# One-hot of the destinations by four scalar comparisons instead of one of two tensors

## The diff under test

The one instruction that compared a row 0..124, broadcast over four edges, with four columns of destinations, broadcast over 125, becomes four instructions. Each compares the row with one column, taken as a scalar for each partition. The last of them signals the semaphore. Layout, types, ring and order stay.

```diff
             def prepare(i, u):
                 st = 4 * i + u
                 dve.wait_ge(s_product, st + 1)
-                dve.tensor_tensor(oh[:, u, :, :], iota_row[0:P, :].unsqueeze(1).to_broadcast([P, G, P]),
-                                  dstB[:, bass.ds(st, 1), :].rearrange("p o j -> p (o j)").unsqueeze(2).to_broadcast([P, G, P]),
-                                  ALU.is_equal).then_inc(s_onehot, 1)
+                for j in range(G):
+                    one_hot_j = dve.tensor_scalar(oh[:, u, j, :], iota_row[0:P, :], dstB[:, bass.ds(st, 1), j], None, ALU.is_equal)
+                one_hot_j.then_inc(s_onehot, 1)
```

## The program it belongs to

```python
ealpha = jnp.exp(alpha - amax[dst])
denom = jax.ops.segment_sum(ealpha, dst, num_segments=n)
attn = ealpha / denom[dst]
out = jax.ops.segment_sum(attn[..., None] * v, dst, num_segments=n)
```

## The kernel as it stood

| what | value |
|---|---|
| median of 3 runs | 3636.46 us (3636.33 to 3637.85) |
| the profiled execution's own time | 3632.67 us |
| its span | 3630.9 us |
| VectorE busy over the span | 2440.5 us (67%) |
| GpSimd busy over the span | 2335.1 us (64%) |
| TensorE busy over the span | 2392.4 us (66%) |
| L471 GpSimd product, 224 | 335.1 us, mean 1532 ns |
| L1188 VectorE comparison, 224 | 301.9 us, mean 1348 ns |
| 2860 to 3130 us, busy: GpSimd, VectorE, TensorE | 270.00, 270.00, 208.41 us |

### One profiled run, no edit

One profiled execution on the slowest core, in us unless ns is written; L12 is line 12 of the kernel. 1 busy time (PEld: TensorE's weight loads), 2 busy tenths in 40 slices (PEclk: granted clock), 3 DMA queues, 4 the chain that ended last, 5 costly groups with the idle time before them and its releaser, 6 DMA issues.

```text
span 3630.9 us, 65303 instructions
## 1 busy us (share of the span) xinstructions
PE 2392.4 (66%) x13359; PEld 1760.6 (48%) x13359; DVE 2440.5 (67%) x6228; ACT 1106.2 (30%) x2332; POOL 2335.1 (64%) x1849
## 2 busy tenths in 40 slices
PE   4666666676666666666666666666302777688995
PEld 2555555555554455555555555544202666534442
DVE  5677777777777777777776777776477999812013
ACT  1344444444444444444444444444200000011010
POOL 3688888888888888888888888888101999500000
PEclk7788888888888888888888888888755999888997
DMA  3233333333333333333333333333301666433431
GB/s 74 70 80 80 82 80 79 82 81 79 83 81 78 83 81 78 83 81 82 80 80 82 81 79 83 81 78 82 52 11 43 185 185 186 125 142 151 166 146 46
DMA packets 494930, 333.88 MB, mean 92 GB/s; under 512 B 354063, under 2 KB 417348, under 8 KB 492500
## 3 DMA queue, kind: packets, MB, share of 16 engines
q1 hardware_dynamic: 317348, 169.58, 17.4%
q0 software_dynamic: 103232, 80.71, 10.3%
q10 hardware_dynamic: 74304, 82.94, 7.5%
HBM read 221.40 MB, written 109.82 MB: 91 GB/s over the span
## 4 chain that ended last, share of the span: by engine, by line
POOL 36%; issue 21%; PE 19%; DVE 10%; DMA 6%; ACT 2%; DVEq 2%; another core or an unknown queue 2%; ACTq 1%; SPq 1%; POOLq 0%
POOL qg L451 20%; POOL xg L444 16%; PE bank L857 9%; PE bank L819 5%; DMA qg<-q_table,idx_slot 4%; DMA xg<-in_x_dram,idx_slot 2%; DVE bufP L1197 2%; DVEq L1200 1%; PE bank L752 1%; PE bank L731 1%; SPq L294 1%; DVE bufR L1175 1%; DVE bufR L1173 1%; DVE bufR L1149 1%
## 5 line engine op out<-in xcount | busy, mean ns | idle before, releaser
L444 POOL DMA_INDIRECT xg<-in_x_dram,idx_slot x800 | 975.6, 1220 | 300.5 <-issue 225.6
L451 POOL DMA_INDIRECT qg<-q_table,idx_slot x800 | 1008.4, 1261 | 243.8 <-issue 243.5
L752 PE MATMUL bank<-W2c,bufA 128*125 128x192 f32 x1600 | 501.7, 402 | 438.3 <-DVE alpha_em L1041 438.3
L1048 DVE TENSOR_SCALAR bufR<-iota_pair,pairA 125x500 bf16<-125x500 f16 x1600 | 686.1, 429 | 0.0
L752 PEld LDWEIGHTS bank<-W2c,bufA 128*125 128x125 f32 x1600 | 299.5, 233 | 531.9 <-DVE alpha_em L1041 269.8
L763 PE MATMUL bank<-bufR 125*125 125x500 bf16 x1600 | 489.5, 439 | 94.1 <-ACT bufR L509 91.3
L471 POOL TENSOR_TENSOR bufA<-bufR,alpha_em 125x544 f32<-125x544 f32 x224 | 335.1, 1532 | 241.7 <-issue 239.5
L1039 DVE TENSOR_TENSOR kt<-kt,qg 125x256 f32<-125x256 f32 x200 | 86.3, 432 | 557.0 <-DMA qg<-q_table,idx_slot 557.0
L1047 DVE TENSOR_SCALAR bufR<-iota_p,loA 125x125 bf16<-125x125 bf16 x1600 | 433.7, 271 | 0.0
L754 PE MATMUL bank<-Wlv,bufA 128*125 128x128 f32 x1600 | 425.7, 355 | 0.0
L763 PEld LDWEIGHTS bank<-bufR 125*125 125x125 bf16 x1600 | 228.9, 158 | 284.8 <-ACT bufR L509 197.2
(11 more groups left out here) (215 smaller groups left out, 3075.3 us busy)
## 6 DMA issues: line engine op xcount, KB each, us to landing
v_table<-bufA SPq DMA_DIRECT2D x200, 272.0 KB, 2.3
adj<-bufR ACTq DMA_DIRECT2D x402, 125.0 KB
bufR<-v_table ACTq DMA_DIRECT2D x112, 272.0 KB, 3.0
bufR<-v_table SPq DMA_DIRECT2D x112, 272.0 KB, 3.0
alpha_em<-adj SPq DMA_DIRECT2D x9, 3125.0 KB, 10.0
bufA<-adj SPq DMA_DIRECT2D x9, 3125.0 KB, 10.9
xg<-in_x_dram,idx_slot POOLq DMA_INDIRECT x800
qg<-q_table,idx_slot POOLq DMA_INDIRECT x800, 2.9
```

What stands on the lines that cost most here:

```text
L444: pool.indirect_dma_start(xg[:, q * G + j, :], None, x, bass.IndirectOffsetOnAxis(ap=idx_slot[:, q, j:j + 1], axis=0)).then_inc(s_x_rows[q ...
L451: pool.indirect_dma_start(qg[:, q * G + j, :], None, q_table, bass.IndirectOffsetOnAxis(ap=idx_slot[:, q, G + j:G + j + 1], axis=0)).then_ ...
L752: pe.matmul(pair_bank(j // 2)[:, j % 2, 0:DK + D], lhsT=hidT[:, q, e], rhs=W2c[:, :], start=True, stop=True)
L1048: m = dve.tensor_scalar(ohp[:, k, j, :], iota_pair[0:P, :], pairA[:, bass.ds(n, 1), j], None, ALU.is_equal)
```

## Forecast, written ahead of the run

GpSimd bounded the weighted sums at 1.51 us a step; VectorE would become the limit at 0.70 + 0.2 + about 0.85 = 1.75 us, adding 54 us over 224 steps. Forecast 3688 us, range 3595 to 3740.

## On the chip

Run time went up by 1.7%.

The kernel became slower: 3685.59 us median of six runs (3678.80 to 3728.67) against 3636.39 (3635.14 to 3640.35). The ratio is 1.0167, 95% interval 1.0109 to 1.0224. The profiled execution took 3678.8 us with a span of 3677.0, 46.1 us longer than the span before.

A forecast was written before the change was run, and what follows sets the result against it.

The forecast's parts named there:

- What bounds the kernel before: Weighted sums: GpSimd's product bounds the step; comparison and product shut each other out, 1.11 plus 0.40, 1.51 us a step.
- the shared way: Weighted sums: path to SBUF from which comparison and product shut each other out; four scalar comparisons need it too, 0.64–0.77 us.
- The sum: Weighted sums: VectorE's comparisons 0.70, addition 0.2, blocked time about 0.85; 1.75 us a step, 54 us added over 224 steps.
- the blocked part: Weighted sums: a comparison stands blocked during most of one GpSimd product, about 0.85 us a step.
- the prediction's other side: Weighted sums: comparisons leave GpSimd alone, product 1.11, step about 1.25 us, 3578 us; faster by over 0.2% had 0.25.
- the likely case: Weighted sums: VectorE becomes the limit, 1.75 us a step, 54 us added; slower by over 0.2% had 0.68.

## Afterwards

### Why the prediction was right, and where one step of it failed

**The main cause.** A comparison that reads the row 0..124 from SBUF and GpSimd's product shut each other out. With the one comparison of two tensors GpSimd set the step, its product of 1.11 us and 0.40 us of waiting, 1.51 us. With four comparisons of the scalar form the product keeps its 1.11 us and VectorE waits: a group of four starts soon after a product has started, ends some 0.67 us after that product's end, and the step becomes 1.71 us on average. The number that shows it: in the changed kernel without the reading of the step's block number (every addition made to block 0), the row moved from SBUF to PSUM took the time from 3680.22 to 3574.93 us and the longest comparison from 1215 to 351 ns. Leaving out the block number alone had only taken the changed kernel from 3685.59 to 3680.22 us, well within its spread of 49.9 us.

It is the splitting that costs, not the form: the scalar form as one instruction over all four edges (three of them compared with the wrong column) took 3603.11 us, less than the 3634.98 of the kernel before. Undisturbed, one such instruction takes 0.46 us and the group of four 0.85.

**What bounds the kernel before.** The prediction said that the one comparison and the product shut each other out, 1.11 plus 0.40 us a step. With the comparison's row moved to PSUM and nothing else changed, the kernel before went from 3634.98 to 3577.27 us, comparison 679 ns instead of 1372, product 1111 instead of 1542. That point holds.

The Trainium skill, page "SBUF — State Buffer", section "Who interferes with whom", says that a VectorE instruction with two SBUF inputs, or one in a 2-port performance mode, contends with a GpSimd instruction that reads SBUF, and that one with at most one SBUF input outside those modes does not. The traces here agree: 1542 and 1111 ns for the product beside a comparison of two SBUF tensors and beside one that reads PSUM.

**That the scalar form needs the shared way too.** The prediction took this from the loop over the edges, where such comparisons on 16-bit types take half of what the two-tensor form took in float32, and are sometimes stretched. It holds: in the changed kernel a comparison took 268 ns at least and 1200 at most, and with the row in PSUM none took more than 351. In float32 the gain is smaller: 500 elements in one instruction took 464 ns at least, against 665 in the two-tensor form.

**The sum.** The prediction put a step at 1.75 us: 0.70 for the four comparisons, 0.2 for the addition, and 0.85 during which a comparison stands blocked. In the changed kernel's timeline from 2961.30 to 2964.66 us two groups start 0.84 and 0.92 us before the product beside them ends, each ends 0.67 after it, and the next group starts 0.13 later: steps of 1.64 and 1.72 us. So the blocked part has the size forecast, and the other two are a little shorter. That the average of the whole stretch, 1.71, came nearer to 1.75 is luck: from 2861 to 3159 us the step was 1.69, and early steps, where two products fell into one group, took 1.98 and raised the average. The added time was put at 54 us and was 49.2 by the medians. With 54 us the 3636.46 before become 3690, not the 3688 that was forecast, and with the changed kernel's spread the nearness of 3688 to 3685.59 says little.

**The step that failed** is the prediction's other side. It said that if the comparisons left GpSimd alone, the step would be 1.25 us, "that of four unblocked comparisons with the addition", and the kernel 3578 us. Its own terms for these, 0.70 and 0.2, make 0.90, so no sum stands behind the 1.25. Made to leave GpSimd alone by the row in PSUM, the changed kernel took 3663.53 us, 1.64 us a step. The prediction counted VectorE's instructions and not the queue that hands them out: a register load of 0.30 us, 0.19 us more of register work, and an address calculation for each comparison, all in order. While a comparison stands blocked, this work is done meanwhile, so in the changed kernel it costs nothing that shows (3680.22 without the load); once the blocking is gone it is the limit. Only with both gone did a step of 1.24 us appear, and that it is so near to 1.25 is luck: comparisons that read PSUM took 0.26 us each from start to start, where the prediction had 0.16 to 0.19. What four comparisons at that pace would cost beside an undisturbed product, no run here shows. The forecast of the likely case was not touched by this.

### What to carry to other kernels

Where VectorE and GpSimd work side by side, look for instructions that run at their least time when the other is idle and well above it when not: that can be the cost of sharing, and one operand read from PSUM took it away here (57.7 us in the kernel before, more than the change lost). For the scalar form it had a price, 339 ns a comparison instead of 274. Splitting the comparison into four made it longer by itself and put the waiting for the product on VectorE; in a loop with dynamic addresses each piece also brings an address calculation, 57 ns here in VectorE's queue. Two limits can lie behind each other: in the changed kernel the row in PSUM alone brought 22.1 us, the block number left out alone 5.4, which is not clear of the spread, and both together 110.7.

### What was not expected of the hardware

The chain of waits of the changed kernel, which follows the work that ended last back to what released it, names VectorE's instruction queue (DVEq). Yet without the reading of the block number (L1200), the queue's largest part in it, the step stayed at 1.71 us. The chain's shares by line, 2949 to 2956 us of the changed kernel:

```profile
by line: issue 29.6%; DVEq L1200 25.7%; DVE bufA L1189 25.1%; DVE bufP L1197 6.4%; DVEq L1189 5.7%; DVEq L1197 3.3%; DVEq L1205 2.6%; DVEq L1187 1.7%; DVEq L1194 0.6%; DVEq L1195 0.6%
```

The chain has no entry for GpSimd's product, though comparisons wait for it: that waiting appears only as a longer instruction, up to 1200 ns instead of 268.

The changed kernel also spreads more than any other here: 3678.80 to 3728.67 us over six runs, where the kernel before spread over 5.2. At the start of the stretch its trace shows another rhythm, two products during one group of four comparisons and none during the next:

```profile
2823.69 2.66 DVE L1189 TENSOR_SCALAR bufA<-iota_row,dstB 125x125 f32<-125x125 f32 x4 [0.19 <-issue]
2823.90 2.18 POOL L471 TENSOR_TENSOR bufA<-bufR,alpha_em 125x544 f32<-125x544 f32 x2 [1.67 <-PE bank L819]
2826.27 0.28 DVE L1197 TENSOR_TENSOR bufP<-bank,bufP 125x136 f32 x1
2826.48 0.85 DVE L1189 TENSOR_SCALAR bufA<-iota_row,dstB 125x125 f32<-125x125 f32 x4
...
2827.26 0.28 DVE L1197 TENSOR_TENSOR bufP<-bank,bufP 125x136 f32 x1
2827.65 2.59 DVE L1189 TENSOR_SCALAR bufA<-iota_row,dstB 125x125 f32<-125x125 f32 x4
```

From 2823.69 to 2827.65 two steps take 3.96 us, 1.98 each, against 1.69 on average from 2861 to 3159. An execution that stays in that rhythm longer would be slower by some 0.3 us a step; whether the two runs above 3720 us did is not shown, as there is no trace of them.
